# The whole attention on f32 queries and keys, one head to 32 rows of the array

**Profile.** How to read it: one execution, slowest core, us unless ns; L and a number is a source line. 1 busy time by engine, 2 the same in 40 slices (tenths; PEclk the granted TensorE clock), 3 DMA queues, 4 the chain that set the end, 5 groups by cost and what they waited for, 6 DMA issues and landing times. The chain is left out here.

```text
span 3942.7 us, 47664 instructions
## 1 busy us (share of the span) xinstructions
PE 3472.0 (88%) x16448; PEld 1595.2 (40%) x16449; DVE 1275.2 (32%) x2245; ACT 999.3 (25%) x2002; POOL 420.9 (11%) x433
## 2 busy tenths in 40 slices
PE   6893999799989997999999799996899989998990
PEld 3452777544444442222222254443344434333440
DVE  4544666404040406767767240000000001000004
ACT  2221555312020201555555211110111111111110
POOL 1100111202020101000000013430000000000006
PEclk8996889799999997999999889998999999999995
DMA  4229777402020105223231501104846473767527
GB/s 140 112 99 213 171 163 166 173 19 80 0 80 11 48 11 128 76 76 110 78 88 58 194 0 51 56 26 160 309 154 231 154 275 126 270 240 267 212 87 259
DMA packets 261738, 509.54 MB, mean 129 GB/s; under 512 B 66360, under 2 KB 79464, under 8 KB 261581
## 3 DMA queue, kind: packets, MB, share of 16 engines
q1 hardware_dynamic: 248300, 477.29, 37.6%
q0 software_dynamic: 10240, 26.67, 2.1%
q10 hardware_dynamic: 3040, 3.44, 0.3%
HBM read 390.13 MB, written 127.12 MB: 131 GB/s over the span
## 5 line engine op out<-in xcount | busy, mean ns | idle before, releaser
L945 DVE TENSOR_REDUCE d_raw<-d_psM 128x1 f32<-128x512 f32 x512 | 331.5, 679 | 95.1 <-PE d_psM L744 93.6
L859 ACT ACTIVATE d_p<-d_psS 128x512 f32<-128x512 f32 x512 | 288.9, 597 | 239.4 <-PE d_psS L766 236.8
L2078 DVE TENSOR_TENSOR g_h<-g_silu,g_psU 128x512 f32<-128x512 f32 x92 | 63.2, 687 | 746.9 <-PE g_psU L1919 439.4
L784 PE MATMUL d_psO<-d_p,d_v 128*32 128x512 f32 x1024 | 270.4, 604 | 7.6 <-issue 5.3
L784 PE MATMUL d_psO<-d_p,d_ones 128*32 128x512 f32 x1024 | 269.2, 605 | 0.0
L1366 PE MATMUL c_psM<-c_xnT,c_w 128*128 128x512 f32 x512 | 223.2, 598 | 3.7 <-ACT c_xnT L1200 3.7
L744 PE MATMUL d_psM<-d_kA,d_qA 128*128 128x512 bf16 x512 | 202.4, 396 | 22.6 <-DMA d_v<-v 15.3
L1375 PE MATMUL c_psA<-c_w,c_hT 128*128 128x512 f32 x512 | 220.4, 592 | 0.0
L1919 PE MATMUL g_psG<-g_wg,g_xT 128*128 128x512 f32 x480 | 219.3, 600 | 0.0
L1968 PE MATMUL g_psD<-g_wd,g_hT 128*128 128x512 f32 x480 | 217.4, 595 | 0.0
L1919 PE MATMUL g_psU<-g_wu,g_xT 128*128 128x512 f32 x480 | 215.9, 593 | 0.0
(11 more groups left out here) (251 smaller groups left out, 5345.3 us busy)
## 6 DMA issues: line engine op xcount, KB each, us to landing
g_wg<-L_ffn_wg SPq DMA_DIRECT2D x32, 2048.0 KB, 12.5
g_wu<-L_ffn_wu SPq DMA_DIRECT2D x32, 2048.0 KB, 11.2
g_wd<-L_ffn_wd SPq DMA_DIRECT2D x32, 2048.0 KB, 9.6
xbuf<-d_zeros SPq DMA_DIRECT2D x16, 1280.0 KB, 6.0
g_x<-xbuf SPq DMA_DIRECT2D x33, 512.0 KB, 10.1
out_e<-g_y SPq DMA_DIRECT2D x32, 512.0 KB, 10.0
b_kA<-k SPq DMA_DIRECT2D x64, 220.5 KB
k<-a_pieces SPq DMA_DIRECT2D x8, 1323.0 KB, 4.8
```

The costliest lines, as they stand in the source:

```text
L784: mm = pe.matmul(psO[at * HD:(at + 1) * HD, 0:nq], w, probs[a][buf][0:G.key_rows, j * nq:(j + 1) * nq], start=(f == 0 and j == 0), stop=(l ...
L859: act.activation(probs[a][buf][0:G.key_rows, 0:n], psS[a][buf][0:G.key_rows, 0:n], ACT.Exp).then_inc(exp_done[a], 1)
L945: dve.tensor_reduce(raw[a][:, f:f + 1], psM[i % 2][:], AX.X, ALU.max).then_inc(max_taken, 1)
```

**Timings so far.**

| what | value |
|---|---|
| median time | 3947.05 us |
| the profiled execution | 3944.55 us, its span 3942.7 us |
| stage c, 784 to 1528 us | TensorE busy 705.34 of 744 us |
| stage d ahead of its loop, 1528 to 1567 us | TensorE busy 21.13 of 39 us |
| loop of stage d, 1567 to 2211 us | TensorE busy 622.09, VectorE 428.69, ScalarE 359.79 of 644 us |
| first and last start of a score product in that loop | 1567.3 and 2207.7 us: 640 us for 256 fills |
| exponential of one 128 x 512 (ScalarE) | 597 ns |
| weight load of 128 x 128, bf16 (loop of d) and f32 (stage c) | 98 and 192 ns |

**Task.**

```python
q = concatenate([q[:, :, :1, :], _rope(q[:, :, 1:, :])], axis=2)   # B=2, 16 heads, N=1024, 32
k = concatenate([k[:, :, :1, :], _rope(k[:, :, 1:, :])], axis=2)
dots = einsum('bhqd,bhkd->bhqk', q, k) * SCALE
attn = softmax(dots, axis=-1)
out  = einsum('bhqk,bhkd->bhqd', attn, v)
```

**Patch.** The whole attention gets a function of its own. Queries and keys are stored and loaded as f32, without pieces. Two steps share a tile of 128 rows, each head on its own 32 rows (`tile_position`). A score tile is a bf16 product of ones with the negated maximum and one f32 product of 32 rows; a maxima product is one f32 product of 32 rows. In each fill come the two heads' scores, the weighing of the fill before, and two maxima products of the next step's heads. The maxima are turned in two groups of 512 queries, both heads together. Stage c drops the split into pieces.

```diff
+def whole_attention(nc, t, scr, spent):
...
+    SLOTS, HEADS_PER_STEP, GROUPS_Q, KT = 4, 2, TOK // BANK, TOK // P
+    STEPS = IMAGES * HEADS // HEADS_PER_STEP
+    BODIES = STEPS // SLOTS
+    PAIRS = HEADS // HEADS_PER_STEP
+    ROWS = HEADS_PER_STEP * HD
+    F = GROUPS_Q * KT
+    QC = BANK // P
+    MAXES = KT * GROUPS_Q * HEADS_PER_STEP
+    PARTS = 8
+    TURN_FIRST, TURN_SECOND = 11, 3
+    CLEAR = EXPERTS * STRIDE // STEPS
...
+        Q, K = ([sb(f"{n}{i}", [P, TOK]) for i in range(SLOTS // 2)] for n in "qk")
+        maxQ = [sb(f"maxQ{i}", [P, TOK], BF16) for i in range(SLOTS // 2)]
...
+        def rows(p, a):
+            at = p % 2 * ROWS + a * HD
+            return slice(at, at + HD)
...
+                    half = slice(p % 2 * ROWS, (p % 2 + 1) * ROWS)
+                    sp.dma_start(Q[p // 2][half, :], scr["q1"][cols, :]).then_inc(loaded[p], 16)
+                    sp.dma_start(K[p // 2][half, :], scr["k1"][cols, :]).then_inc(loaded[p], 16)
+                    sp.dma_start(V[p][:], scr["v1"][b].rearrange("(c k) d -> k c d", k=P)[:, :, bass.ds(j * ROWS, ROWS)]
+                                 ).then_inc(loaded[p], 16)
...
+                def max_fill(s, p, n):
+                    f, a = divmod(n, HEADS_PER_STEP)
+                    c, h = divmod(f, 2)
+                    r = rows(p, a)
+                    pe.wait_ge(max_taken, s * MAXES + n + 1)
+                    pe.matmul(psM[a][:], Q[p // 2][r, c * P:(c + 1) * P], K[p // 2][r, h * BANK:(h + 1) * BANK],
+                              start=True, stop=True, tile_position=(r.start, 0)).then_inc(max_full, 1)
+                def turn(s, g):
+                    pe.wait_ge(max_ready, s * GROUPS_Q + g + 1)
+                    pe.wait_ge(max_placed, s * GROUPS_Q + g + 1)
+                    pe.sem_inc(carried, 1)
+                    for c in range(QC):
+                        mm = pe.transpose(psT[:, g * BANK + c * P:g * BANK + (c + 1) * P],
+                                          maxT[g][:, c, :, :].rearrange("p a r -> p (a r)"), identb[:])
+                    mm.then_inc(max_turned, 1)
+                def minus_max(s, p, i, a):
+                    g, r = i // KT, rows(p, a)
+                    pe.wait_ge(exp_done[a], s * F + i + 1)
+                    pe.matmul(psS[a][i % 2][:], ones_b[r, :], maxQ[p // 2][r, g * BANK:(g + 1) * BANK],
+                              start=True, stop=False, tile_position=(r.start, 0))
+                def scores(p, i, a):
+                    g, kt = divmod(i, KT)
+                    r = rows(p, a)
+                    pe.matmul(psS[a][i % 2][:], K[p // 2][r, kt * P:(kt + 1) * P], Q[p // 2][r, g * BANK:(g + 1) * BANK],
+                              start=False, stop=True, tile_position=(r.start, 0)).then_inc(s_full[a], 1)
+                def weigh(s, p, i):
+                    g, kt = divmod(i, KT)
+                    for a in range(2):
+                        pe.wait_ge(exp_done[a], s * F + i + 3)
+                    if kt == 0:
+                        pe.wait_ge(o_taken, s * GROUPS_Q + g + 1)
+                    for at in range(4):
+                        a = at % 2
+                        w = V[p][:, kt, a * HD:(a + 1) * HD] if at < 2 else ones[:]
+                        mm = pe.matmul(psO[at * HD:(at + 1) * HD, :], w, probs[a][i % 2][:], start=(kt == 0), stop=(kt == KT - 1),
+                                       tile_position=(0, at * HD))
+                    mm.then_inc(o_full if kt == KT - 1 else av_done, 1)
+                def step(s, p, nxt):
+                    for i in range(F):
+                        if nxt is not None and i == 0:
+                            pe.wait_ge(loaded[nxt], loads_of[nxt])
+                        if i % KT == 0:
+                            pe.wait_ge(max_placed, s * GROUPS_Q + i // KT + 2)
+                        for a in range(2):
+                            minus_max(s, p, i, a)
+                        for a in range(2):
+                            scores(p, i, a)
+                        if i:
+                            weigh(s, p, i - 1)
+                        if nxt is not None:
+                            for a in range(2):
+                                max_fill(s + 1, nxt, 2 * i + a)
+                        if i == TURN_SECOND:
+                            turn(s, 1)
+                        if nxt is not None and i == TURN_FIRST:
+                            turn(s + 1, 0)
+                    weigh(s, p, F - 1)
...
+                def place(s, p, g):
+                    half = slice(p % 2 * ROWS, (p % 2 + 1) * ROWS)
+                    act.wait_ge(max_turned, s * GROUPS_Q + g + 3)
+                    act.copy(maxQ[p // 2][half, g * BANK:(g + 1) * BANK], psT[:, g * BANK:(g + 1) * BANK]).then_inc(max_placed, 1)
...
+                def step(s, p, nxt):
+                    for i in range(F):
+                        for a in range(2):
+                            act.wait_ge(s_full[a], s * F + i + 1)
+                            used(s, i, a)
+                            act.activation(probs[a][i % 2][:], psS[a][i % 2][:], ACT.Exp).then_inc(exp_done[a], 1)
+                        if i == KT:
+                            take(s, p, 0)
+                        if i == TURN_SECOND:
+                            place(s, p, 1)
+                        if nxt is not None and i == TURN_FIRST:
+                            place(s + 1, nxt, 0)
...
+                def reduce(s, n):
+                    f, a = divmod(n, HEADS_PER_STEP)
+                    c, h = divmod(f, 2)
+                    g, c = divmod(c, QC)
+                    dve.wait_ge(max_full, s * MAXES + n + 1)
+                    dve.tensor_reduce(raw[:, g, a, c, h:h + 1], psM[a][:], AX.X, ALU.max).then_inc(max_taken, 1)
+                def split(s, g):
+                    base = 2 * (s * GROUPS_Q + g)
+                    dve.wait_ge(max_taken, s * MAXES + (g + 1) * (MAXES // 2) + 2)
+                    dve.tensor_reduce(negmax[g][:], raw[:, g], AX.X, ALU.max, negate=True).then_inc(raw_step, 1)
+                    dve.wait_ge(raw_step, base + 1)
+                    dve.wait_ge(max_turned, s * GROUPS_Q + g + 1)
+                    high = maxT[g][:, :, :, 0].rearrange("p c a -> p a c")
+                    dve.tensor_copy(high, negmax[g][:]).then_inc(raw_step, 1)
+                    dve.wait_ge(raw_step, base + 2)
+                    dve.tensor_tensor(maxT[g][:, :, :, 1].rearrange("p c a -> p a c"), negmax[g][:], high, ALU.subtract).then_inc(max_ready, 1)
+                def invert(s, p, part):
+                    n = BANK // PARTS
+                    by = sums[p % 2][:, part * n:(part + 1) * n]
+                    dve.wait_ge(o_taken, (s + 1) * GROUPS_Q + 1)
+                    done = dve.reciprocal(by, by)
+                    if part == PARTS - 1:
+                        done.then_inc(inv_ready, 1)
+                def step(s, p, nxt):
+                    for i in range(F):
+                        if nxt is not None:
+                            reduce(s + 1, 2 * i)
+                            reduce(s + 1, 2 * i + 1)
+                            if i % KT == KT - 1:
+                                split(s + 1, i // KT)
+                        if 1 <= i <= PARTS:
+                            invert(s - 1, (p - 1) % SLOTS, i - 1)
...
-                        sp.wait_ge(split_step, ck * (3 * QK) + 3 * u + 3)
-                        dst = scr["q1" if u < QK // 2 else "k1"][:, bass.ds(b * D + u % (QK // 2) * P, P), cols]
-                        sp.dma_start(dst.rearrange("s p n -> p s n"), pieces[u % 2][:]).then_inc(p_stored[u % 2], 16)
+                        sp.wait_ge(sum_ready, ck * QK + u + 2)
+                        sp.dma_start(scr["q1" if u < QK // 2 else "k1"][bass.ds(b * D + u % (QK // 2) * P, P), cols],
+                                     turned[u % 2]).then_inc(p_stored[u % 2], 16)
...
-                def high(ck, u):
-                    act.wait_ge(sum_ready, ck * QK + u + 2)
-                    act.wait_ge(p_stored[u % 2], ck * (16 * QK // 2) + 16 * (u // 2) + 16)
-                    place = 0 if u < QK // 2 else K_PLACE[0]
-                    act.copy(pieces[u % 2][:, place, :], turned[u % 2]).then_inc(high_ready, 1)
-
...
-                    s, r = turned[u % 2], rest
-                    place = (0, 1, 2) if u < QK // 2 else K_PLACE
-                    high, mid, low = (pieces[u % 2][:, place[j], :] for j in range(3))
-                    base = ck * (3 * QK) + 3 * u
+                    s = turned[u % 2]
                     dve.wait_ge(r_full, ck * QK + u + 1)
+                    dve.wait_ge(p_stored[u % 2], ck * (16 * QK // 2) + 16 * (u // 2) + 16)
                     dve.tensor_tensor(s, psR[u % 2][:], sin[:], ALU.mult).then_inc(r_taken, 1)
                     dve.wait_ge(r_taken, ck * QK + u + 3)
                     dve.wait_ge(cos_done, ck * QK + u + 2)
```

(71 more changed lines are left out.)

145 lines of the change are left out of this document (added).

**Forecast.** TensorE was taken to set the attention's pace (busy 560.56 of 580 us). Savings of 26 us (loop), 7 (loads), 2 (turning) and 5 (split) summed to 40 us, 3907 us; leaning lower, it predicted 3900 us, 3845 to 3975.

**After the run.** Run time went up by 0.52%.

The changed kernel takes 3966.42 us (median; 3960.64 to 3970.72), the kernel before, run beside it, 3944.49 us. The ratio is 1.0052, with an interval of 1.0037 to 1.0066.

| stretch | before, us | after, us | difference |
|---|---|---|---|
| up to stage d's first instruction | 1528.22 | 1500.49 | -27.7 |
| from there to the first maxima product | 12.16 | 9.21 | -3.0 |
| first maxima product to first score product | 26.88 | 46.55 | +19.7 |
| first to last score product (the loop) | 640.41 | 670.04 | +29.6 |
| from there to the end | 1735.05 | 1733.88 | -1.2 |

What follows compares the result with a forecast made beforehand.

Steps and rivals of the forecast that it cites:

- Products on different rows run side by side: Attention loop: f32 products on different row quarters overlap, giving a 1.1 us stretch and about 2.2 us a fill with weighing.
- The strongest adverse case named, overlap only in pairs: Attention loop: f32 products on different rows overlap only in pairs, 1.0 us more a fill, about 4150 us; slower overall 0.20.
- VectorE takes part of it back: Attention loop: maxima of 0.66 us share one engine and delay the next products, giving 2.3 to 2.45 us a fill.
- 256 fills at 2.4 us, so 26 us saved: Attention loop: each of 256 fills takes 2.4 us instead of about 2.5, saving 26 us.
- The turning in two steps, about 2 us saved ahead of the loop: Ahead of the attention loop: turning the maxima in two steps saves about 2 us.
- Three loads in place of fifteen, 7 us saved: Start of attention: fewer loads take some 7 us from the 15.28 us of waiting ahead of the first product.
- The dropped split of queries and keys, 5 us and mostly off TensorE's path: Stage before the attention: dropping the split saves some 5 us, mostly off TensorE's path.

**Why the prediction was wrong.**

The change was forecast 47 us faster, and it came out slower by 22 us, 0.5% and clear of the noise (0.37 to 0.66%). The main cause is the place of the turnings. Twice in each step of two heads, the turning of the maxima (transposes over all rows of the array) stood between the maxima products and the next scores. These share the array only as neighbours; parted, they ran one behind the other, and the fill took 3.57 us in place of about 2.5. With the turnings moved ahead of the maxima products, and nothing else, the kernel took 3929.04 us in place of 3966.42, and the loop 637.4 us in place of 670.0: it was then 0.4% faster than before. The second cause, about as large as the outcome itself, is the start: with cheap bf16 products there in place of the f32 ones the kernel took 3944.47 us.

- **Products on different rows run side by side: right.** Two maxima products, two of the negated maxima and two of scores took 1.19 us together, where 1.1 plus 0.1 was forecast, and the ordinary fill with the weighing 2.19 us for 2.2. With the maxima products put on the rows of the scores a fill took 6.01 us at half the clock, by an estimate 3.0 us at the full one. The strongest adverse case named, overlap only in pairs (4150 us), did not occur; the slower time came another way.
- **VectorE takes part of it back: right, and sized well.** Fills of 2.19 and 2.49 us alternate, 2.34 us on average, where 2.3 to 2.45 were forecast. With half of each reduction left out all ordinary fills took 2.19 us and the kernel 3926.39 us.
- **256 fills at 2.4 us, so 26 us saved: the step that failed.** The 2.5 us of before was an average over whole steps, with its turnings and its three fills without maxima products; the 2.4 us of after was an ordinary fill. Sixteen fills at 2.4 us are 38.4 us; a step took 41.37 us, against 40.13 us before. The two turnings make 2.1 us of this (39.28 us a step with them moved). Another 1.2 us lies where one step ends: the last maxima products have no scores beside them and the second scores of the next step no maxima products, so that two fills take 5.90 us instead of 4.7. That part is read from the trace and was not removed by a run: putting the maxima products ahead of the weighing took 3934.12 us, with the turnings' loss gone, but 5.77 us at the border, since now the weighing waited for VectorE. The two passes from one body of the loop to the next cost 13.1 us above ordinary steps, before 7.2 us; why they cost more was not tried. The loop lost 29.6 us where 26 should have been gained.
- **The turning in two steps, about 2 us saved ahead of the loop: wrong, the stretch from the first maxima product to the first score is 19.7 us longer.** Its granted clock was 0.5 before as after. A bf16 product hid behind the reductions there, 1.39 us for a pair; an f32 product takes 2.1 us at that clock and then holds the only bank of its head until the reduction is over, 2.85 us for a pair, sixteen times. With cheap bf16 products in its place the stretch took 23.7 us instead of 46.5. The forecast took no price for it, although the windows of the kernel before had shown the clock there, 0.52.
- **Three loads in place of fifteen, 7 us saved: right in direction, too large.** The first product came 9.21 us into the stage, before 12.16 us: 3.0 us.
- **The dropped split of queries and keys, 5 us and mostly off TensorE's path: wrong, it lay on that path.** The stage before the attention became 27.7 us shorter. With the split put back and all else as changed, the kernel took 3988.89 us, 22 us more. ScalarE's copy of each piece waited for VectorE's rotated numbers, 94.0 us in all, and the evacuation of PSUM for the values stood behind these copies in the same queue, so TensorE waited too (three times, up to 5.2 us). This gain is why the outcome is 0.5% and not more than 1%.

Taken one at a time from 3966.42 us, the turnings are worth 37 us and the start 22 us. If they add up, 3907 us is an estimate for a kernel with both mended; it was not run. That the forecast's sum was 3907 us as well is chance: it had 5 us for the split that gave 22, and 26 us for a loop that would give about 3 with the turnings moved.

**What to carry to other kernels.**

Products on separate row quarters save time only while they are neighbours in TensorE's order. List for every product which one stands beside it, at the turnings, at the end of a step and ahead of the loop as well, and move anything that uses all rows next to something that uses all rows already. Compare whole steps with whole steps: an average that holds the special fills must not be set against an ordinary fill. And price the stretch ahead of a loop at the granted clock of its own rows.

**What the runs showed of the hardware.**

- A TensorE that shows as busy 1499.80 of 1500 us kept a granted clock of 0.51 when its f32 products lay on two quarters of the rows at a time, with the full-row weighing after them. With the same number of products on four quarters at a time the loop ran at 0.98, though it too began at the lower level (0.50 from 1555 to 1563 us). Busy time alone does not say which of the two levels is granted. What makes the difference was not tried further.
- A pause at the end of a body of the loop cost more than the pause: TensorE idled 2.62 us, and the next products ran at the lower clock, 0.50 from 1728 to 1738 us; ScalarE loaded a table (1.28 us) ahead of its first exponential, and the weighing waited for that. The two fills there took 8.71 and 4.12 us in place of 3.54 and 2.19:

```profile
1728.18 0.61 PE L1051 MATMUL d_psS<-d_maxQ,d_ones_b 32*128 32x512 bf16 x2 [2.62 <-issue]
...
1728.59 1.06 PE L1058 MATMUL d_psS<-d_q,d_k 32*128 32x512 f32 x2
...
1730.60 1.28 ACT L1150 ACT_TABLE_LOAD   x1 [3.79 <-PE d_psS L1058]
...
1733.21 1.07 PE L1071 MATMUL d_psO<-d_p,d_v 128*32 128x512 f32 x2 [0.58 <-ACT d_p L1150]
```

The record of a product that takes 0.59 us in other fills takes 1.06 us here.
- An addition of 128 x 512 on VectorE took 4.29 us, in place of 0.69 us at the least, while GpSimd ran an addition over 128 x 2048 (4.97 us) beside it. In the run with the split of queries and keys put back, ScalarE's copy waited for it, and TensorE behind that copy stood idle for 4.39 us; in the changed kernel the same long addition held up nothing on TensorE.
